# Eight-core macaron layer: gate products per block, held outputs in rounds 0 and 1, another handover order, y stored by tiles from SyncE

## Chip, cores and metric

One Trainium2 chip, 8 cores, one batch element on each, no traffic between them. The metric is the device time of the slowest core in microseconds (us).

## What is computed

For each of 8 batch elements (T = 2048 tokens, D = 1024) three parts follow one another on x:

```python
x = x + 0.5 * ffn(layernorm(x))     # part 0
x = x + gla(layernorm(x))           # gated linear attention
x = x + 0.5 * ffn(layernorm(x))     # part 1, the same weights
```

```python
# ffn (H=8 heads, E=8 experts, P=128)
gate_v = top2_gate(x, sel_v_w); gate_o = top2_gate(x, sel_o_w)   # sigmoid, top 2 of 8, normalised
v   = sum_e gate_v[e] * (x @ v_w[h, e])
ctx = softmax(q k^T / sqrt(P)) @ v                               # per head, 2048 x 2048
out = sum_h sum_e (gate_o[h, e] * ctx[h]) @ o_w[h, e]
# gla: q, k, v projections, cumlogsumexp over keys, a recurrent 128x128 state per head,
# rms norm, low-rank gate silu(x @ Wg1.T @ Wg2.T), output projection Wo
```

## The kernel before

Every engine has a program written out by hand in order; semaphores (`Signal`, `wait_ge`) tie them. A `wait_ge` on a count that the same engine has waited for already is left out (lines 48 to 51).

**A feed-forward part (`ffn(f)`, f = 0 or 1).** There are 32 slots (NSL), slot n being head n // 4 and quarter n % 4 of 512 query tokens. A slot has 16 rounds, one per tile of 128 keys. In round t2 PE issues the scores of round t2 + 2 (one 128x512 matmul, banks 4 and 5 in turn), then the groups that `slot_groups` placed in this round, then the context of round t2 (4 matmuls of 129 columns into the accumulator PBT). ACT makes the exponential of each score tile (line 1032). A group is 8 matmuls of 512 columns: values of the next head ("v"), its queries and keys ("q", "k"), or an output group ("o", n, j), with tile j // 2 of the slot and half j % 2 of the model width. "turn" is 4 transposes of the slot's context.

**Output of a slot.** ACT copies context and sums out of PBT in round 2 of the next slot (`keep_context`), PE turns the context (`turn_context`, line 680), DVE multiplies it by the gates of the 8 experts (`gated_context`, lines 1274 to 1287: four products, one per block of 128 tokens, into GCTX, named ARN in the trace), and PE runs 8 output groups on it. Block tl is read by groups 2 tl and 2 tl + 1. DVE adds each group to X (`out_add`, line 1294). The gates come by a broadcast DMA (line 1007) that ACT issues in round 8.

**Head 7 (slots 28 to 31)** has no work of a next head to fill the rounds. Five of the 8 groups of slot n - 1 run in slot n, the last three (o5, o6, o7) are held for slot n + 1. The PSUM banks of the groups go round by 4, in slot 31 by 3 (`bank_numbers`). In slot 31 of part 0 the steps of `NORM_AHEAD` start the layernorm of the attention: s = statistics, v = variance, h = shift (DVE, line 1161), t = 8 transposes (PE, line 622), p = copy into XN (DVE, line 1166). t0 to t3 all use bank 3. ACT normalises tiles 0 to 3 after the exponentials of rounds 5, 7, 9, 12 (line 958) and makes the deviations in rounds 2 and 14. On DVE the steps of one round stand behind the output add of that round.

**Handover** (part 0 to attention). HAND_PE, HAND_DVE and HAND_ACT are the orders by hand: o, O = output groups of slots 30 and 31, T/c = turn and gate products, t/n/p = layernorm tiles, s, v, h, d = statistics, variance, shift, deviation, g = low-rank gate group (PE) and its copy (DVE, line 1391), k, q, v = first keys, queries, values, e = copy of the values, l, i = logarithm and inverse. `q` on ACT is the Silu of the queries (line 1094), which frees banks 0 and 1. ACT may normalise tile i only once tile i - 2 is turned (three buffers). Attention then begins with two gate matmuls (banks 0 and 1) and `chunk_scores` (transposes of line 823).

**End of part 1.** `final_groups`: o5, o6, o7 of slot 30, the turn of slot 31 (bank 4), its 8 groups. After that ACT issues the 16 stores of y, each 128 x 1024 f32, as their tiles are done, and waits for all. SyncE (`sp_program`) only loads half of x at the start.

Of the kernel before, what the change touches and what calls it, by code (L numbers as in the profile page):

```python
# [13 lines left out]
D = 1024  # L14
H = 8
E = 8
NT = 16
# [87 lines left out]
NSL = H * 4  # L105
# [7 lines left out]
def lead_groups():  # L113
# [3 lines left out]

NORM_AHEAD = {
    NSL - 2: ((7, "s0"), (9, "s1"), (11, "s2"), (13, "s3"), (15, "v0")),
    NSL - 1: ((3, "h0"), (5, "s4"), (7, "s5"), (8, "t0"), (9, "p0"), (9, "s6"), (10, "t1"), (11, "p1"),  # L120
              (11, "s7"), (12, "t2"), (12, "v1"), (13, "p2"), (14, "t3"), (15, "p3")),
}

# [1 line left out]
def slot_groups(n):  # L125


    h, q4 = n // 4, n % 4
    if n == 0:
        placed = []  # L130
        for t2 in range(NT):
            h0, i = (0, t2 + 2) if t2 + 2 < NT else (1, t2 + 2 - NT)
            placed += [(t2, ("v", h0, i, 0)), (t2, ("v", h0, i, 1))]
            if t2 < 6:
                placed.append((t2, ("gate", t2 + 2)))
            if t2 in (6, 10):
                placed.append((t2, ("gate", "om1" if t2 == 6 else "om2")))
            if t2 >= 14:
                placed.append((t2, ("gt", t2 - 14)))
        return placed  # L140
    ahead, close = [], []
    if h + 1 < H:
        if n in (1, 2):
            ahead = [("v", 1, i, eg) for i in range(7 * n - 5, 7 * n + 2) for eg in range(2)]
        elif q4 < 3:
            ahead = [("v", h + 1, i, eg) for i in range((0, 5, 10)[q4], (5, 10, 16)[q4])
                     for eg in range(2)]
        else:
            ahead = [("k", h + 1, g) for g in range(4)] + [("q", h + 1, g) for g in range(3)]
            close = [("q", h + 1, 3)]  # L150
    out = [("o", n - 1, j) for j in range(8)] if n > 0 else []
    if not ahead:
        held = [("o", n - 2, j) for j in range(5, 8)] if n > NSL - 4 else []
        placed = list(zip((0, 1, 3), held)) + list(zip((6, 8, 10, 12, 14), out))
    else:
        lead = ahead[:{1: 12, 2: 9}.get(n, 6)]
        rest = ahead[len(lead):]
        groups = list(lead)
        for j in range(max(len(out), len(rest))):
            groups += out[j:j + 1] + rest[j:j + 1]  # L160
        groups += close
        placed = [(k * 16 // len(groups), group) for k, group in enumerate(groups)]
    if n > 0:
        at = 7 if n == 1 else 1
        placed = ([p for p in placed if p[0] < at] + [(at, ("turn", n - 1))] + [p for p in placed if p[0] >= at])
    if n == 1:
        placed += [(2, ("gt", 2)), (3, ("gt", 3)), (3, ("twos", 1))]
    for at, step in NORM_AHEAD.get(n, ()):
        placed.append((at, ("ln", step)))
    return sorted(placed, key=lambda p: p[0])  # L170


def final_groups():
    for j in range(5, 8):
        yield ("o", NSL - 2, j)
    yield ("turn", NSL - 1)
    for j in range(8):
        yield ("o", NSL - 1, j)


def bank_numbers():

    banks = {}
    turn = 0
    for n, group in ([(0, g) for k in range(4) for g in prologue_groups(k)] + [(0, g) for g in lead_groups()]
                     + [(n, g) for n in range(NSL) for _, g in slot_groups(n)]):
        if group[0] not in ("twos", "gate", "ln"):
            banks[group] = turn
            turn = (turn + 1) % (4 if n < NSL - 1 else 3)
    for group in final_groups():  # L190
        if group[0] == "turn":
            banks[group] = 4
        elif group[1] == NSL - 1:
            banks[group] = 2 + group[2] % 2
        else:
            banks[group] = group[2] % 2
    return banks
# [13 lines left out]
HAND_PE = ("o5 o6 T0 o7 O0 g0 O1 k0 O2 k1 O3 t4 O4 q0 t5 O5 q1 t6 O6 t7 O7 t8 v0 t9 v1 t10 g1 t11 g2 "  # L211
           "t12 t13 t14 t15 g3").split()
HAND_DVE = ("h1 o5 o6 c o7 s8 O0 g0 s9 O1 s10 O2 s11 v2 O3 k0 p4 O4 s12 k1 p5 O5 h2 s13 p6 O6 s14 p7 O7 "
            "s15 v3 p8 h3 p9 p10 e0 g1 p11 e1 q0 q1 g2 p12 p13 p14 p15 g3").split()
HAND_ACT = ("n4 n5 n6 k0 k1 n7 l0 l1 i0 i1 d2 n8 n9 n10 d3 n11 n12 q n13 n14 n15").split()


def build_program():
# [16 lines left out]
    y = nc.dram_tensor("y", [128, NT * D], F32, kind="ExternalOutput")  # L235
# [3 lines left out]
    def sb(name, part, free, dt):  # L239
        return stk.enter_context(nc.sbuf_tensor(name, [part, free], dt))  # L240
# [4 lines left out]
    with stk:  # L245
        X = sb("X", 128, NT * D, F32)
# [4 lines left out]
        QKW = sb("QKW", 128, 2048, BF16)  # L251
# [26 lines left out]
        G1 = KH  # L278
# [110 lines left out]
        def FHQ(f, h, q4):  # L389
            return (f * H + h) * 4 + q4  # L390
# [43 lines left out]
        BA = PSB[0:2]  # L434
        BSC = PSB[2:4]
        BO = PSB[4:6]
# [35 lines left out]
        def SUMS(n):  # L472
            return LNS[:, 48 + 4 * (n % 2):52 + 4 * (n % 2)]

        def RC(n):
            return RCS[:, 4 * (n % 3):4 * (n % 3) + 4]
# [13 lines left out]
        def SL(f, n):  # L490
            return f * NSL + n
# [4 lines left out]
        def sp_program(e):  # L496
            sp = Engine(e)

            def load_x(i):
                S.x_in[i].on(sp.e.dma_start(X[:, i * D:(i + 1) * D], din["x"].ap()[:, i * D:(i + 1) * D]))  # L500

            load_x(1)
            load_x(3)
            for p in range(len(P.all)):
                if p == P.last(("fsel", 0)):
                    for i in range(9, NT, 2):
                        load_x(i)


        def pool_program(e):  # L510
# [89 lines left out]
        def pe_program(e):  # L600
            pe = Engine(e)
            freed = {}

            def weights_landed(last):

                for k in range(4):
                    pe.wait_ge(S.landed[k], (last - k + 3) // 4)

            def mm(out, lhsT, rhs, start, stop):
                return pe.e.matmul(out, lhsT, rhs, start=start, stop=stop, skip_group_check=True)  # L610
# [278 lines left out]
            def low_rank_group(g):  # L889
                weights_landed(P.last("wg1"))  # L890
                pe.wait_ge(S.ln_xn, NT + 4 * g + 4)
                pe.wait_bank(freed, g % 2)
                for dc in range(ND):
                    last = mm(BA[g % 2], QKW[:, dc * 128:(dc + 1) * 128],
                              XN[:, dc * T + g * 512:dc * T + (g + 1) * 512], dc == 0, dc == ND - 1)
                S.g1_ps.on(last)
                freed[g % 2] = (S.g1_ev, g + 1)

            def handover():
                for step in HAND_PE:  # L900
# [51 lines left out]
        def act_program(e):  # L952
            act = Engine(e)
# [114 lines left out]
            def handover():  # L1068
                for step in HAND_ACT:
                    kind, k = step[0], int(step[1:] or 0)  # L1070
                    if kind == "n":
                        normalize_tile(1, k)
                    elif kind == "d":
                        deviation(1, k)
                    elif kind == "k":
                        key_exponential(0, k)
                    elif kind == "l":
                        key_logarithm(0, k)
                    elif kind == "i":
                        key_inverse(0, k)  # L1080
                    else:
                        queries(0)
# [39 lines left out]
            handover()  # L1122
            gla()
            ffn(1)
            for i in range(NT):
                q4, tl = i // 4, i % 4
                act.wait_ge(S.o_ev, FHQ(1, H - 1, q4) * 8 + tl * 2 + 2)
                S.y_out.on(act.e.dma_start(y.ap()[:, i * D:(i + 1) * D], X[:, i * D:(i + 1) * D]))
            act.wait_ge(S.y_out, NT)


        def dve_program(e):
            dve = Engine(e)
            v = dve.e
# [139 lines left out]
            def gated_context(f, n):  # L1274
                m = SL(f, n)
                dve.wait_ge(S.sums, m + 1)
                S.rc.on(v.reciprocal(RC(n), SUMS(n)))
                dve.wait_ge(S.tt_ps, m + 1)
                dve.wait_ge(S.gbc, m + 1)
                dve.wait_ge(S.o_ps, m * 8)  # L1280
                turned = PSB[BANK["turn", n]].bitcast(BF16)
                for tl in range(4):
                    c = slice(tl * 128, (tl + 1) * 128)
                    S.gctx.on(v.tensor_tensor(  # L1284
                        GCTX.rearrange("p (x t) -> p x t", x=E)[:, :, c],
                        turned[:, c].rearrange("p (o t) -> p o t", o=1).to_broadcast([128, E, 128]),
                        GBC.rearrange("p (x t) -> p x t", x=E)[:, :, c], ALU.mult))
# [100 lines left out]

            def evict_low_rank(g):
                dve.wait_ge(S.g1_ps, g + 1)  # L1390
                S.g1_ev.on(v.tensor_copy(G1[:, g * 512:(g + 1) * 512], BA[g % 2]))

            def handover():
                S.gnws.on(v.tensor_scalar(GNWS, GNW[:, :], SCALE_GLA, None, ALU.mult))
# [140 lines left out]
```

## Time and profile before

| | us |
|---|---|
| median of 3 runs | 3022.56 |
| lowest, highest | 2884.76, 3328.6 |
| profiled execution | 2883.38 |
| its span, slowest core | 2881.7 |
| its span, fastest core | 2877.8 |

The page gives an engine's busy time as a share of the span. A row of a timeline has the start in us from the span's start, the duration, the engine, the line, the operation, output and inputs, the count merged into the row and in brackets how long the engine was idle before it and what released it. The duration of 8 matmuls, 1.89, includes the tail of the last; the next instruction follows 1.73 after the start.

### The profile page before, as it was taken

The numbers are of one execution on the slowest core, as the hardware profiler recorded it, in microseconds if no ns is written. First come the engines' busy times: TensorE is split into PE (matmuls) and PEld (weight loads), VectorE is DVE, ScalarE is ACT, GpSimd is POOL, SyncE is SP. The second block draws the span as 40 slices with busy tenths as digits, with TensorE's granted clock in tenths as the row PEclk, the third lists the DMA queues.
The fourth block names the chain that finished last, engine by engine and source line by source line (L and its number), as shares of the span: only waits on it lengthen the run. The fifth ranks groups of instructions, "written<-read, shape, count | busy, mean of one in ns | idle before, by whom it ended". The sixth has DMA issues, their size and how long they took to land.

```text
span 2881.7 us, 51267 instructions; the slowest of 8 cores (2877.8 to 2881.7 us)
## 1 busy us (share of the span) xinstructions
PE 2812.9 (98%) x17548; PEld 1476.6 (51%) x17548; DVE 1581.5 (55%) x3894; ACT 873.8 (30%) x1491; POOL 400.1 (14%) x666
## 2 busy tenths in 40 slices
PE   6999999999999999998999999999999999999998
PEld 5445555555555555545665544555555555555554
DVE  5864545454554545456776685454545455554533
ACT  4122222222222222345663412222222222222232
POOL 2311111111111010310201031111111111100000
PEclk8999999999999999999999999999999999999999
DMA  9263343343423230630313124323233232322134
GB/s 179 26 98 52 59 67 59 59 67 59 63 46 58 50 59 30 101 68 1 41 21 41 21 35 89 67 45 67 59 61 65 59 67 59 49 51 49 34 70 147
DMA packets 147658, 172.77 MB, mean 60 GB/s; under 512 B 61904, under 2 KB 135120, under 8 KB 139216
## 3 DMA queue, kind: packets, MB, share of 16 engines
q0 software_dynamic: 132224, 84.98, 24.9%
q10 hardware_dynamic: 14320, 81.37, 8.1%
q1 hardware_dynamic: 864, 3.15, 0.4%
q8 instruction: 150, 2.46, 0.3%
q14 instruction: 100, 0.82, 0.1%
HBM read 245.47 MB, written 8.91 MB: 88 GB/s over the span
## 4 chain that ended last, share of the span: by engine, by line
PE 93%; DVE 3%; issue 2%; DMA 1%; ACT 1%; ACTq 0%; DVEq 0%; POOL 0%; POOLq 0%
PE psp L610 75%; PE pbt L610 8%; PE psb L610 8%; DMA X<-x 1%; PE psp L680 0%; PE pbt L622 0%; DVE ARN L1441 0%; ACT QH L1094 0%; DVE ARN L1284 0%; DVE XN L1166 0%; DVE VACC L1270 0%; DVE VACC L1145 0%; DVE VACC L1146 0%; ACT VH L958 0%; DVE VH L1356 0%
## 5 line engine op out<-in xcount | busy, mean ns | idle before, releaser
L1294 DVE SCALAR_TENSOR_TENSOR X<-psp,RCS,X 128x512 f32<-128x512 f32 x512 | 382.8, 749 | 666.4 <-PE psp L610 666.0
L1032 ACT ACTIVATE CTXH<-psb 128x512 bf16<-128x512 f32 x512 | 305.3, 598 | 844.1 <-PE psb L610 843.8
L1032 ACT ACTIVATE EXPT<-psb 128x512 bf16<-128x512 f32 x512 | 304.8, 597 | 826.6 <-PE psb L610 825.6
L610 PE MATMUL psp<-WB,ARN 128*128 128x512 bf16 x1792 | 420.1, 380 | 3.7 <-DVE ARN L1284 2.9
L1270 DVE SCALAR_TENSOR_TENSOR VACC<-psp,GTM,VACC 128x128 f32<-128x128 f32 x1536 | 420.1, 342 | 2.7 <-DVE VACC L1270 2.2
L610 PE MATMUL psp<-WA,XN 128*128 128x512 bf16 (+1 forms) x2048 | 415.6, 352 | 2.4 <-DVE VACC L1270 2.3
L610 PE MATMUL psp<-ARN 128*128 128x512 bf16 x1536 | 364.0, 380 | 1.3 <-DVE ARN L1284 1.3
L1267 DVE TENSOR_SCALAR VACC<-psp,GTM 128x128 f32<-128x128 f32 x512 | 173.8, 347 | 304.1 <-PE psp L610 293.1
L610 PE MATMUL psp<-WB,XN 128*128 128x512 bf16 x1280 | 299.1, 379 | 1.3 <-DVE VACC L1270 1.3
L610 PE MATMUL psp<-ARN,XN 128*128 128x512 bf16 x1280 | 297.8, 379 | 1.2 <-DVE VACC L1270 1.0
L610 PEld LDWEIGHTS psp<-WA,XN 128*128 128x128 bf16 x2048 | 198.6, 98 | 171.0 <-issue 4.5
L610 PEld LDWEIGHTS psp<-WB,ARN 128*128 128x128 bf16 x1792 | 175.0, 98 | 196.0 <-issue 8.1
L610 PE MATMUL psp<-XN,QKW 128*128 128x512 bf16 x1056 | 253.3, 384 | 6.3 <-ACT QH L1094 4.3
L610 PE MATMUL psp<-WA,ARN 128*128 128x512 bf16 x1024 | 241.9, 379 | 0.0
L610 PEld LDWEIGHTS psp<-ARN 128*128 128x128 bf16 x1536 | 150.0, 98 | 163.1 <-issue 3.7
L610 PE MATMUL psb<-QH,U 128*128 128x512 bf16 x512 | 194.3, 379 | 6.0 <-ACT CTXH L1032 5.7
L610 PEld LDWEIGHTS psp<-ARN,XN 128*128 128x128 bf16 x1280 | 124.5, 98 | 136.6 <-issue 3.2
L610 PE MATMUL psb<-QH,KH 128*128 128x512 bf16 x512 | 193.8, 379 | 0.0
L610 PEld LDWEIGHTS psp<-WB,XN 128*128 128x128 bf16 x1280 | 124.5, 98 | 134.9 <-issue 2.8
L1284 DVE TENSOR_TENSOR ARN<-psp,ARN 128x1024 bf16<-128x1024 bf16 x248 | 153.1, 680 | 27.8 <-PE psp L610 25.0
L610 PEld LDWEIGHTS psp<-XN,QKW 128*128 128x128 bf16 x1056 | 102.9, 99 | 115.0 <-issue 11.2
L610 PEld LDWEIGHTS psp<-WA,ARN 128*128 128x128 bf16 x1024 | 100.2, 98 | 107.6
(158 smaller groups left out, 2539.8 us busy)
## 6 DMA issues: line engine op xcount, KB each, us to landing
ARN<-gsc ACTq DMA_DIRECT2D x64, 1024.0 KB, 5.9
WA<-fv POOLq DMA_DIRECT2D x96, 128.0 KB, 4.2
WB<-fo POOLq DMA_DIRECT2D x96, 128.0 KB, 4.2
ARN<-fo POOLq DMA_DIRECT2D x96, 128.0 KB, 4.1
ARN<-fv POOLq DMA_DIRECT2D x80, 128.0 KB, 4.6
WB<-fv POOLq DMA_DIRECT2D x80, 128.0 KB, 4.2
WA<-fo POOLq DMA_DIRECT2D x64, 128.0 KB, 4.3
y<-X ACTq DMA_DIRECT2D x16, 512.0 KB, 6.2
```

The source lines that it names most:

```text
L610: return pe.e.matmul(out, lhsT, rhs, start=start, stop=stop, skip_group_check=True)
L1032: S.es.on(act.e.activation(ES(r), BS[r % 2], AF.Exp, scale=SCALE_FFN))
L1267: S.vacc.on(v.tensor_scalar(vacc[eg], part, gcol, None, ALU.mult))
L1270: S.vacc.on(v.scalar_tensor_tensor(vacc[eg], part, gcol, vacc[eg], ALU.mult, ALU.add))
L1284: S.gctx.on(v.tensor_tensor(GCTX.rearrange("p (x t) -> p x t", x=E)[:, :, c], turned[:, c].rearrange("p (o t) -> p o t", o=1).to_broadcast ...
L1294: S.o_ev.on(v.scalar_tensor_tensor(x, PSB[BANK["o", n, j]], RC(n)[:, j // 2:j // 2 + 1], x, ALU.mult, ALU.add))
```

## The change

- `gated_context`: the wait for all output groups of the slot before (`o_ps >= m * 8`) becomes one per block: block tl waits for groups 2 tl and 2 tl + 1 of that slot.
- Head 7: the held groups go to rounds 0, 0, 1 (before 0, 1, 3), the five groups of the slot before to rounds 3, 6, 9, 11, 14 (before 6, 8, 10, 12, 14).
- `final_groups`: the turn of slot 31 stands before o7.
- h0 in round 2 of slot 31 instead of 3.
- The low-rank groups of the handover and their copies use banks 4 and 5 (BO) instead of 0 and 1 (BA).
- HAND_DVE: h3 ahead of p8, g1 after e1, the query products q0, q1 after p15. HAND_ACT: n11 ahead of d3, q last.
- y: SyncE stores tile by tile as soon as the adds are done, of the last tile the first half; ACT stores the last half.

```diff
 NORM_AHEAD = {
-    NSL - 1: ((3, "h0"), (5, "s4"), (7, "s5"), (8, "t0"), (9, "p0"), (9, "s6"), (10, "t1"), (11, "p1"),
+    NSL - 1: ((2, "h0"), (5, "s4"), (7, "s5"), (8, "t0"), (9, "p0"), (9, "s6"), (10, "t1"), (11, "p1"),
               (11, "s7"), (12, "t2"), (12, "v1"), (13, "p2"), (14, "t3"), (15, "p3")),
@@ slot_groups
         held = [("o", n - 2, j) for j in range(5, 8)] if n > NSL - 4 else []
-        placed = list(zip((0, 1, 3), held)) + list(zip((6, 8, 10, 12, 14), out))
+        placed = list(zip((0, 0, 1), held)) + list(zip((3, 6, 9, 11, 14), out))
@@ final_groups
-    for j in range(5, 8):
+    for j in range(5, 7):
         yield ("o", NSL - 2, j)
     yield ("turn", NSL - 1)
+    yield ("o", NSL - 2, 7)
     for j in range(8):
         yield ("o", NSL - 1, j)
@@
-            "s15 v3 p8 h3 p9 p10 e0 g1 p11 e1 q0 q1 g2 p12 p13 p14 p15 g3").split()
-HAND_ACT = ("n4 n5 n6 k0 k1 n7 l0 l1 i0 i1 d2 n8 n9 n10 d3 n11 n12 q n13 n14 n15").split()
+            "s15 v3 h3 p8 p9 p10 e0 p11 e1 g1 g2 p12 p13 p14 p15 q0 q1 g3").split()
+HAND_ACT = ("n4 n5 n6 k0 k1 n7 l0 l1 i0 i1 d2 n8 n9 n10 n11 d3 n12 n13 n14 n15 q").split()
@@ sp_program
+            for i in range(NT):
+                q4, tl = i // 4, i % 4
+                end = (i + 1) * D - (512 if i == NT - 1 else 0)
+                sp.wait_ge(S.o_ev, FHQ(1, H - 1, q4) * 8 + tl * 2 + (2 if i < NT - 1 else 1))
+                S.y_out.on(sp.e.dma_start(y.ap()[:, i * D:end], X[:, i * D:end]))
@@ low_rank_group (and evict_low_rank likewise)
-                pe.wait_bank(freed, g % 2)
+                pe.wait_bank(freed, 4 + g % 2)
-                    last = mm(BA[g % 2], QKW[:, dc * 128:(dc + 1) * 128],
+                    last = mm(BO[g % 2], QKW[:, dc * 128:(dc + 1) * 128],
-                freed[g % 2] = (S.g1_ev, g + 1)
+                freed[4 + g % 2] = (S.g1_ev, g + 1)
@@ act_program
-            for i in range(NT):
-                q4, tl = i // 4, i % 4
-                act.wait_ge(S.o_ev, FHQ(1, H - 1, q4) * 8 + tl * 2 + 2)
-                S.y_out.on(act.e.dma_start(y.ap()[:, i * D:(i + 1) * D], X[:, i * D:(i + 1) * D]))
-            act.wait_ge(S.y_out, NT)
+            act.wait_ge(S.o_ev, FHQ(1, H - 1, 3) * 8 + 8)
+            half = slice(NT * D - 512, NT * D)
+            S.y_out.on(act.e.dma_start(y.ap()[:, half], X[:, half]))
+            act.wait_ge(S.y_out, NT + 1)
@@ gated_context
-                dve.wait_ge(S.o_ps, m * 8)
                 turned = PSB[BANK["turn", n]].bitcast(BF16)
                 for tl in range(4):
                     c = slice(tl * 128, (tl + 1) * 128)
+                    dve.wait_ge(S.o_ps, m * 8 - 6 + 2 * tl)
```

## Rows read from the trace of the kernel before

**Rows 1.** The page, busy us, share of the span, instructions.
```profile
PE 2812.9 (98%) x17548; PEld 1476.6 (51%) x17548; DVE 1581.5 (55%) x3894; ACT 873.8 (30%) x1491; POOL 400.1 (14%) x666
```

**Rows 2.** Stretches: length, busy PE, PEld, DVE, ACT, POOL, clock, DMA share, GB/s.
```profile
1318.70:1339.30 20.60, 12.91 (x74) 6.38 (x75) 9.08 (x15) 8.95 (x9) 0.00 (x0) 0.75 0.00 1
...
2856.10:2878.00 21.90, 19.60 (x96) 8.82 (x93) 11.34 (x17) 0.67 (x2) 0.00 (x0) 1.00 0.97 346
```

**Rows 3.** Timeline of PE, part 0, slot 29: held group, then three rounds.
```profile
1215.12 1.89 PE L610 MATMUL psp<-WB,ARN 128*128 128x512 bf16 x8
1216.84 0.39 PE L610 MATMUL pbt<-U,CTXH 128*128 128x129 bf16 x4
...
1217.73 0.39 PE L610 MATMUL pbt<-U,EXPT 128*128 128x129 bf16 x4
1218.29 0.38 PE L610 MATMUL psb<-QH,U 128*128 128x512 bf16 x1 [0.17 <-ACT CTXH L1032]
```

**Rows 4.** Timeline, part 1, slot 28: turn, gate products, first output.
```profile
2774.37 0.39 PE L680 MATMUL psp<-IDT,GOTM 128*128 128x128 bf16 x4
...
2774.93 2.48 DVE L1284 TENSOR_TENSOR ARN<-psp,ARN 128x1024 bf16<-128x1024 bf16 x4 [1.24 <-PE psp L680]
...
2775.37 0.38 PE L610 MATMUL psb<-QH,U 128*128 128x512 bf16 x1
...
2777.49 1.89 PE L610 MATMUL psp<-ARN 128*128 128x512 bf16 x8
```

**Rows 5.** Timeline of PE, part 1, slot 31: first output.
```profile
2843.74 1.89 PE L610 MATMUL psp<-WB,ARN 128*128 128x512 bf16 x8 [1.08 <-DVE ARN L1284]
```

**Rows 6.** Timelines of PE and ACT, part 0, slot 31: around round 6.
```profile
1261.20 0.39 PE L610 MATMUL pbt<-U,EXPT 128*128 128x129 bf16 x4
1266.47 0.59 PE L610 MATMUL psb<-QH,U 128*128 128x512 bf16 x1 [4.88 <-ACT CTXH L1032]
...
1270.01 0.39 PE L610 MATMUL pbt<-U,CTXH 128*128 128x129 bf16 x4
...
1264.60 1.24 ACT L958 ACTIVATE VH<-X,VACC 128x1024 bf16<-128x1024 f32 x1 [4.88 <-DVE VACC L1161]
```

**Rows 7.** Timeline of DVE, part 0, slot 31: a copy into XN, an output add.
```profile
1276.62 0.68 DVE L1166 COPY XN<-psp 128x1024 bf16<-128x1024 bf16 x1
...
1279.02 0.75 DVE L1294 SCALAR_TENSOR_TENSOR X<-psp,RCS,X 128x512 f32<-128x512 f32 x1 [0.21 <-PE psp L610]
```

**Rows 8.** Timelines of PE and DVE, handover: o7, first output, add of o6.
```profile
1286.17 1.89 PE L610 MATMUL psp<-ARN 128*128 128x512 bf16 x8
1289.01 1.89 PE L610 MATMUL psp<-ARN 128*128 128x512 bf16 x8 [0.94 <-DVE ARN L1284]
...
1286.22 0.75 DVE L1294 SCALAR_TENSOR_TENSOR X<-psp,RCS,X 128x512 f32<-128x512 f32 x1 [0.98 <-PE psp L610]
```

**Rows 9.** Timelines of PE, ACT and DVE, handover: t10, g1, g2, g3, chunk scores.
```profile
1318.74 0.61 PE L622 MATMUL pbt<-IDT,GTM 128*128 128x128 bf16 x8 [0.77 <-DVE XN L1166]
1323.62 3.57 PE L610 MATMUL psp<-XN,QKW 128*128 128x512 bf16 x8 [4.28 <-ACT QH L1094]
...
1328.92 1.89 PE L610 MATMUL psp<-XN,QKW 128*128 128x512 bf16 x8 [0.94 <-DVE XN L1166]
...
1334.60 3.56 PE L610 MATMUL psp<-XN,QKW 128*128 128x512 bf16 x8 [1.05 <-DVE XN L1166]
...
1339.32 0.61 PE L823 MATMUL pbt<-IDT,EXPT 128*128 128x128 bf16 x8
...
1321.10 1.28 ACT L1094 ACT_TABLE_LOAD   x1
...
1318.67 0.17 DVE L1161 SCALAR_TENSOR_TENSOR VACC<-VACC 128x4 f32<-128x4 f32 x1
```

**Rows 10.** Timeline of PE, end of part 1: the last 8 groups.
```profile
2863.17 13.97 PE L610 MATMUL psp<-WB,ARN 128*128 128x512 bf16 x64 [1.44 <-DVE ARN L1284]
```

**Rows 11.** Tile y: from issue to landing of the 16 stores.
```profile
DMA to landing us min/median/max: 3.0/6.2/7.9
```

More of the change, by code:

```diff
@@ L1390, in evict_low_rank @@
                 dve.wait_ge(S.g1_ps, g + 1)
-                S.g1_ev.on(v.tensor_copy(G1[:, g * 512:(g + 1) * 512], BA[g % 2]))
+                S.g1_ev.on(v.tensor_copy(G1[:, g * 512:(g + 1) * 512], BO[g % 2]))
             def handover():
```

## Prediction

> **What bounds the kernel now.** I read the cores first (2877.8 to 2881.7 us, so there is one time to explain), then the busy line of the page: TensorE (PE) is busy 98% of the span, DVE 55%, ACT 30% [rows 1]. So a microsecond counts only if PE is idle in it or runs at the lower clock. Next I read who PE waits for, in stretches of time. Nearly nothing is lost in the steady heads; the waits lie at the start, in the last four slots of head 7 of each part, in the handover and at the end. The edit touches the last three. The stretches view shows the worst piece: in the 20.60 us from 1318.70 PE is busy 12.91 and the granted clock is 0.75; in the last 21.90 us the DMA engines are 97% busy with the y stores [rows 2]. Then I read the timelines of PE, DVE and ACT at each wait. The losses that this edit can reach sum to about 24 us (C 6.6, E 12, the rest 5), 0.8% of the time.
>
> **Prices used throughout.** From one output group to the next instruction is 1.73 us (8 matmuls); a score and a context cost 0.22 each, so a round without a group is 0.44 of PE, while ACT needs 0.6 for its exponential. PE may be two scores ahead. So two rounds between groups are free, and three are not: the third score comes 0.56 after the context before it instead of 0.22, a loss of 0.34 [rows 3]. A result takes about 0.17 to reach the next engine (the turn's transposes end at 2774.76, the gate products start at 2774.93); the four products take 2.48, 0.62 each [rows 4].
>
> **A. Rounds 3, 6, 9, 11, 14 instead of 6, 8, 10, 12, 14.** Before, slots 29 to 31 have one three-round gap (held group at 3, output at 6). After, 3 to 6, 6 to 9 and 11 to 14 are such gaps: two more, 0.68 per slot. Slots 29 and 30 in both parts: 4 x 0.68 = +2.7. Slot 31 of part 1 has no scores in rounds 14 and 15, so one more gap: +0.3. Slot 28 had five rounds without a group after the turn: from turn to first output 3.12 where the work is 2.44, a loss of 0.68 [rows 4]. After, the score at 2775.37 is late by 0.11, the output then waits 0.2 for the first product (2774.93 + 0.62 + 0.17), and three gaps cost 1.02: 1.3, so +0.6 in each part, +1.3. Together **+4.3**. The lower bound is 0, if ACT gets ahead while the two held groups run; the upper is this.
>
> **B. The bank in slot 31, part 1.** Banks there go round by three, so before the first output took the turn's bank and waited for all four products: it starts at 2843.74 after a wait of 1.08 and 0.15 more [rows 5]. After, it takes the bank of o6, whose sum is made before the products: **-1.2**.
>
> **C. Slot 31, part 0.** A ring of waits stops PE for 4.88 us: ACT stands at the first normalised tile, which waits for the shift h0; DVE has that behind the gate products, and these wait for the held group of round 3; the next scores wait for ACT. Afterwards the clock is low. The context of 1270.01 would have come at 1261.20 + 0.23 + 0.22 + 1.73 = 1263.38, so 6.6 are lost [rows 6]. After, three products need only the turn, o7 runs right behind it, and h0 comes 4 us after the turn; by the same prices one score (round 6) waits 0.3. But a new thing is late. The transposes t1 and t2 share one bank with the copies p0 and p1 before them. On DVE, out-add o2 now precedes p0 (both in round 9) and o3 precedes p1 (round 11); before, outputs in 8, 10, 12 stood behind them. So t1 stands 0.27 + 0.67 + 0.68 + 0.14 = 1.76 behind the end of the group where 0.45 of other work lies between (copy and add in [rows 7]): 1.3, twice. Loss after 2.9, so **-3.7**. Bounds: 0 and 1.3 each for the two waits.
>
> **D. Handover, first output.** It starts at 1289.01 instead of 1287.90, since the products waited for o7 [rows 8]. After, DVE begins once o6 is added and RC made (1286.22 + 0.67 + 0.17 = 1287.06), the first is out at 1287.7, the fourth waits for o7 and ends by 1289.6, where g0, now on the turn's bank, needs it: **-1.1**. All DVE work behind it comes as much earlier.
>
> **E. Handover, low-rank groups.** g1 waits 4.28 us for bank 1, that is for the Silu of the queries, which ACT does behind d3, n11, n12 and a table load of 1.28; then PE runs at low clock. g3 does too (3.56 for 8 matmuls), and a gate group waits 0.73 for g3's copy [rows 9]. On banks 4 and 5 nothing of that stands before g1. In the clock of before: h3 still comes at 1318.67 (variance v3 is bound by DVE), p8 now follows it, so t10 moves from 1318.74 to 1319.6. g1 1320.05 (was 1323.62), t11 1321.8, p11 done 1323.3, g2 1323.5 (was 1328.92), t12 and t13 to 1326.1. ACT makes n15 1326.0 to 1327.2, since it needs t12's end and takes 1.24; t15 1327.5, p14 and p15 to 1329.05, g3 1329.2 (was 1334.60). ACT's table load and Silu end at 1329.6, under g3. I take g3 at the low clock, as its neighbourhood is as thin as before; the next transposes come 4.0 behind it instead of 4.72 (the 0.73 is gone): 1333.2 against 1339.32, **-6.1**. Bounds: g3 at full clock -7.8; g1 and t11 at low clock (+2.1) -4.0.
>
> **F. The last head's end.** The first of 8 last outputs waits 1.44, in all 1.6 behind the turn [rows 10]. With o7 between turn and output the products are ready 0.1 before it is free: **-1.6**.
>
> **G. y.** The last store lands at best 3.0 after its issue [rows 11]. It is halved to 256 KB; at the 346 GB/s of the stretch [rows 2] half a tile is 0.76 us less. Bounds: 0, and half of 3.0 (1.5). I take **-0.7**, nearer the rate. The Trainium skill (DMA: Bandwidth & Descriptors, on the fixed cost per transfer) says that some 2 us of a transfer do not depend on its size; by that only the bytes' share shrinks, and the sum stays; scaling the whole landing would make it 0.8 lower. The early stores move 15 tiles from a burst behind ACT to SP, where nothing else is queued by then. They fall into slots where the DMA share is 0.15; 16 tiles add 1.5 us each over 90 us, so the gate broadcast, wanted some 12 us after its issue, keeps its slack. Cost 0, and one tile's 1.5 if that cover is gone.
>
> In other slots the block waits cost nothing: DVE has already waited for all those groups at its out-adds, so no new wait is issued.
>
> **Sum.** 4.3 - 1.2 - 3.7 - 1.1 - 6.1 - 1.6 - 0.7 = -10.1. The profiled execution took 2883.38 (span 2881.7): **2873.3 us**. The median of the runs shown, 3022.56, is 4.8% higher than that execution, the lowest, 2884.76, is 0.05% higher; my number is for an execution like the profiled one.
>
> **Rivals.**
> - *The gaps cost nothing and t1, t2 do not wait* (ACT and DVE have slack while two held groups run). For it: ACT idles 1.5 us per group. Against: the 0.34 and the order of DVE's list are fixed. It gives -10.1 - 4.3 - 2.6 = -17.0: 2866.4.
> - *The handover keeps its pace.* g1's wait goes, but the ring n13, t13, p13 to n15, t15, p15 sets g3 as before and only the 0.73 is won. For it: before g3 PE waited for copies of XN, not for Silu. Against: n12 to n15 start 4 us earlier without the Silu before them. E is -0.7: 2878.7.
> - *Slower: the clock.* If the two new waits of C and the 1.6 before t10 bring TensorE to its lower level, all PE work behind them doubles: in slot 31 t1 to t3, two outputs, scores and contexts, about 6.6; in the handover t10, g1, t11, g2, 4.3. That is +10.9, so 2884.2, just slower than before; it decides once 10.1 us of work are doubled. For it: low clock at g3 after waits of 0.65 and about 1.05 (3.56 for its 8 matmuls, [rows 9]). Against: full clock after 0.94 (1328.92) and after 1.44 [rows 9, 10]. The Trainium skill (TensorE: Matmul & The Clock Gate, Part 1) states that the slow clock is the default and activity lifts it, which speaks for this rival; the trace agrees as to the 3.57 us of g1 behind 4.28 idle.
> - *The change does not do what it says in the slots* because the products still wait: excluded, as o_ps of o5 and o6 is past when they start.
>
> **Numbers.** Forecast 0.55 (2869 to 2877), free gaps 0.15, pace kept 0.17, clock 0.13. The range 2864 to 2885 takes in all but the outer ends of the first and last rival. About 2% (58 us) is what a measurement of this kernel can tell from no change; every case lies well within it: 0.98, with 0.01 on either side.
>
> **What would show it.** C: no 5 us wait near 1261, but two of about 1.3 on XN or the bank before t1 and t2. A: score waits of 0.17 twice as often or more in the last slots, each with 0.34 of delay. B, F: no wait on ARN at 2843 and 2863. E: g1 right behind t10, the Silu after n15, clock well over 0.75. G: y issues from SP between 2800 and 2880. I am wrong if the handover's g3 does not move by 4 us or more, or if low-clock groups appear in slot 31.

## The result and the profile after

| | before | changed |
|---|---|---|
| median of 6 executions | 2998.23 | 3067.05 |
| lowest, highest | 2883.88, 3328.6 | 2869.95, 3335.32 |
| executions at the higher clock | 2883.88 to 2884.76 | 2869.95 to 2870.70 |
| ratio of these | | 0.9952, 95% interval 0.993 to 0.9973 |

In four of the six executions before and three of the six after, the cores of one die or of both stood at a lower granted clock (0.857 against 0.995 in the changed kernel's first profile) and took 3 to 16% longer, so each median of six depends on how low that clock was, and the times given with the runs below are medians of the other executions.

The range of 2864 to 2885 missed the median, 3067.05, by 182 us, though it holds every execution of the third row. Among these the kernel is 0.48% faster (2884.32 to 2870.52), where the forecast was 2873.3 / 2883.38 = 0.9965, that is 0.35%: within 2%, as forecast.

The profile shown from here on is of the run of the changed kernel named e5 below (2865.7 to 2869.4 us on its cores). Its page, answering to [rows 1]:

```profile
PE 2808.0 (98%) x17548; PEld 1476.0 (51%) x17548; DVE 1581.0 (55%) x3894; ACT 874.5 (30%) x1491; POOL 399.9 (14%) x666
```

What PE waited for between 1200 and 1350 us, each line with us in total, times, longest:

```profile
PE psp L628 <- DVE XN L1171: 2.3, 2, 1.2
PE pbt L628 <- DVE XN L1171: 2.3, 2, 1.6
PE psb L616 <- DVE XN L1171: 2.1, 2, 1.1
PE psb L616 <- ACT CTXH L1038: 1.0, 6, 0.2
PE psb L616 <- ACT EXPT L1038: 0.5, 3, 0.2
```

No wait over 1.64 us is left: the 4.88 of [rows 6] and the 4.28 of [rows 9] are gone. Since the distance between two like instructions repeats from core to core within about 0.1 us where the clock is alike, I compare stages: a stage goes from one turn of a context (the transposes of line 680, now 686) to the next, and its length is the difference of their starts in the timeline. Median of the 8 cores; "like for like" takes out the 1.73 us of each output group that now stands on the other side of a turn:

| stage | before | changed, like for like | difference | forecast |
|---|---|---|---|---|
| slots 28, 29, 30, part 0 | 18.35, 21.99, 21.50 | 19.07, 22.13, 22.14 | +1.5 | +2.0 |
| slot 31, part 0 | 30.16 | 26.52 | -3.6 | -3.7 |
| handover, to the chunk scores | 51.72 | 44.14 | -7.6 | -7.2 |
| slots 28, 29, 30, part 1 | 18.35, 21.98, 21.57 | 19.10, 22.13, 22.14 | +1.5 | +2.0 |
| slot 31, part 1 | 25.07 | 24.15 | -0.9 | -0.9 |
| last turn to the end | 21.54 | 17.46 | -4.1 | -2.3 |

The differences sum to -13.2, the time fell by 13.8. Between them lie 1432.5 to 1435.1 us of attention and heads that no edit touches and that vary by 2 us between cores of the same execution, so an agreement of the two within 1 us is partly chance.

**Rounds (A).** Part 0, slot 28, in the timeline of PE, answering to [rows 3, 4]:

```profile
1198.51 0.39 PE L616 MATMUL pbt<-U,EXPT 128*128 128x129 bf16 x4
1199.07 0.38 PE L616 MATMUL psb<-QH,U 128*128 128x512 bf16 x1 [0.17 <-ACT CTXH L1038]
...
1201.89 0.39 PE L616 MATMUL pbt<-U,EXPT 128*128 128x129 bf16 x4
1202.45 0.38 PE L616 MATMUL psb<-QH,U 128*128 128x512 bf16 x1 [0.17 <-ACT EXPT L1038]
```

The score of each third round comes 0.56 after the context before it instead of 0.22, and there are now three such gaps in a slot.

**Slot 31 of part 0 (C)**, PE, answering to [rows 6]; then **the handover (E)**, answering to [rows 9]:

```profile
1264.91 0.39 PE L616 MATMUL pbt<-U,EXPT 128*128 128x129 bf16 x4
1265.47 0.38 PE L616 MATMUL psb<-QH,U 128*128 128x512 bf16 x1 [0.17 <-ACT CTXH L1038]
...
1272.68 0.61 PE L628 MATMUL psp<-IDT,GTM 128*128 128x128 bf16 x8 [1.16 <-DVE XN L1171]
...
1277.06 0.61 PE L628 MATMUL psp<-IDT,GTM 128*128 128x128 bf16 x8 [1.16 <-DVE XN L1171]
...
1316.73 0.61 PE L628 MATMUL pbt<-IDT,GTM 128*128 128x128 bf16 x8 [1.64 <-DVE XN L1171]
1317.18 1.89 PE L616 MATMUL psb<-XN,QKW 128*128 128x512 bf16 x8
1318.90 0.61 PE L628 MATMUL pbt<-IDT,GTM 128*128 128x128 bf16 x8
1320.57 1.89 PE L616 MATMUL psb<-XN,QKW 128*128 128x512 bf16 x8 [1.05 <-DVE XN L1171]
...
1326.25 1.89 PE L616 MATMUL psb<-XN,QKW 128*128 128x512 bf16 x8 [1.05 <-DVE XN L1171]
1327.98 0.59 PE L616 MATMUL psp<-KH,QKW 128*128 128x512 bf16 x2
1328.41 0.61 PE L829 MATMUL pbt<-IDT,EXPT 128*128 128x128 bf16 x8
```

The long wait has become a delay of 0.34 (0.56 instead of 0.22, 0.17 of it idle), and in its place stand the two forecast waits of t1 and t2. In the handover g1 follows t10 at once; t10 waits 1.64 for p8, which stands behind h3; and all three low-rank groups run at full clock (1.89, before 3.57 and 3.56 for g1 and g3); of the eight cores one still has g3 at 3.42. Two stretches answering to [rows 2], of the handover and of the end, with the same columns:

```profile
1314.50:1328.20 13.70, 9.30 (x80) 5.50 (x78) 9.42 (x17) 7.74 (x9) 0.00 (x0) 1.00 0.01 1
2843.00:2869.00 26.00, 22.26 (x118) 10.51 (x116) 11.89 (x18) 1.75 (x4) 0.00 (x0) 1.00 0.36 142
```

The granted clock of the handover is 1.00 (before 0.75), and the DMA engines are busy 36% of the last stretch (before 97%).

**The end (F, G)**, answering to [rows 10, 11]. PE's last instructions:

```profile
2849.33 0.39 PE L686 MATMUL psb<-IDT,GOTM 128*128 128x128 bf16 x4
2849.56 15.70 PE L616 MATMUL psp<-WB,ARN 128*128 128x512 bf16 x72
```

The stores of y: issues, duration in ns (min/median/max), first and last start, landing:

```profile
L513 SPq DMA_DIRECT2D y<-X x16: 332/332/347, 2793.4 to 2864.5; - x16
L1133 ACTq DMA_DIRECT2D y<-X x1: 344/344/344, 2866.2 to 2866.2; - x1
...
DMA to landing us min/median/max: 2.0/2.9/5.0
```

Nine groups run without a wait, and the median landing is 2.9, before 6.2.

### The profile page after: what moved, and what is told of

Same layout as the page of the kernel before. It is cut to its first block, busy times and chain, and to the rows that moved or that the text cites. A ratio compares the mean times of both kernels' runs of the same rounds, so it can differ in the third digit from the quotient of the medians.

```text
span 3261.7 us, 51278 instructions; the slowest of 8 cores (2866.4 to 3261.7 us)
## 1 busy us (share of the span) xinstructions
PE 3215.3 (99%) x17548; PEld 1605.9 (49%) x17548; DVE 1587.8 (49%) x3894; ACT 877.2 (27%) x1491; POOL 401.5 (12%) x666
## 4 chain that ended last, share of the span: by engine, by line
PE 97%; DVE 1%; DMA 1%; issue 1%; ACT 0%; ACTq 0%; DVEq 0%
PE psp L616 79%; PE psb L616 9%; PE pbt L616 8%; DMA X<-x 1%; PE pbt L628 1%; PE psp L686 0%; PE pbt L829 0%; DVE XN L1171 0%; DVE VACC L1150 0%; DVE VACC L1151 0%; ACT CTXH L1038 0%; ACT VH L964 0%; ACTq L1123 0%; ACT EXPT L1038 0%; PE psp L628 0%
## 5 line engine op out<-in xcount | busy, mean ns | idle before, releaser
L616 PE MATMUL psp<-WA,XN 128*128 128x512 bf16 (+1 forms) x2048 | 488.0, 396 | 0.9 <-DVE VACC L1275 0.9
L616 PE MATMUL psp<-WB,ARN 128*128 128x512 bf16 x1792 | 480.1, 421 | 0.9 <-ACT QH L984 0.8
L616 PE MATMUL psp<-ARN 128*128 128x512 bf16 x1536 | 411.0, 417 | 0.1
L616 PE MATMUL psp<-ARN,XN 128*128 128x512 bf16 x1280 | 341.7, 420 | 0.0
L616 PE MATMUL psp<-WB,XN 128*128 128x512 bf16 x1280 | 335.9, 413 | 0.9 <-DVE VACC L1275 0.9
L616 PEld LDWEIGHTS psp<-WA,XN 128*128 128x128 bf16 x2048 | 218.4, 107 | 215.1 <-issue 178.0
L616 PE MATMUL psp<-XN,QKW 128*128 128x512 bf16 x1024 | 275.9, 419 | 0.0
L616 PE MATMUL psp<-WA,ARN 128*128 128x512 bf16 x1024 | 267.7, 409 | 0.0
L616 PE MATMUL psb<-QH,U 128*128 128x512 bf16 x512 | 212.1, 414 | 2.2 <-ACT CTXH L1038 1.2
L616 PE MATMUL psb<-QH,KH 128*128 128x512 bf16 x512 | 213.6, 418 | 0.0
```

## The experiments

"Changed" is e5, 2870.29 us (2870.28 at lowest); the ratios are to the kernel before. Differences of stages are within one profile each; differences of times between runs carry the 2 us of the untouched stretch.

**The changed kernel again.**

> The changed kernel once more, beside the two that change its stores. Expected by every theory: 2869.5 to 2871 us, and the same stretches as on the four undisturbed cores of its first profile: 20.85, 22.13, 22.14 for slots 28 to 30, 24.80 for slot 31 of part 0, 44.15 for the handover, 20.70 for slot 31 of part 1, and 19.2 to 20.4 from the last turn to the end of the span.

2870.29 us, 0.9951 (0.9934 to 0.9969). Stages 20.80, 22.13, 22.14, 24.79, 44.14, 20.70 and 19.2 to 20.1: as expected. One core took 45.83 in the handover.

**The handover: banks, lists, or what runs ahead?**

```diff
# e1: changed kernel
-HAND_DVE = "... s15 v3 h3 p8 p9 p10 e0 p11 e1 g1 g2 p12 p13 p14 p15 q0 q1 g3"
+HAND_DVE = "... s15 v3 p8 h3 p9 p10 e0 g1 p11 e1 q0 q1 g2 p12 p13 p14 p15 g3"
-HAND_ACT = "... n10 n11 d3 n12 n13 n14 n15 q"
+HAND_ACT = "... n10 d3 n11 n12 q n13 n14 n15"
-                    last = mm(BO[g % 2], QKW[...      # and its wait, and evict_low_rank
+                    last = mm(BA[g % 2], QKW[...
```

> The changed kernel with the handover of before: low-rank groups and their copies back on banks 0 and 1, the DVE and ACT lists as before. The handover stretch (turn of the last slot's context in the handover to the first transposes of the chunk scores) takes 51.6 or 53.4 us on the cores of the kernel before and 44.15 us on those of the changed one. Theory (the banks and lists carry most of the gain): the wait of 4.28 us on the Silu is back in front of g1 and the stretch takes 50.5 to 52.5, about 1.1 less than before since the gate products no longer wait for o7; the time goes up by 6.5 to 8.5 us against the changed kernel. Rival (the gain comes from what runs ahead of the handover, earlier held groups and layernorm steps): the stretch stays under 47.

2875.30 us, 0.997 (0.9959 to 0.9982). The stretch is 50.07 to 50.41 on seven cores, 52.34 on one; 44.14 with the new handover. So E is worth 6.1 at equal clock and what runs ahead of it, D above all, 1.5 (51.72 to 50.2). The time differs by 5.0, less than the 6.5 to 8.5 expected: I had reckoned from the cores of before with a group at low clock (53.4), and what is left of the gap is within the 2 us by which the untouched stretch varies.

```diff
# e2: kernel before
-                    last = mm(BA[g % 2], QKW[...      # and its wait, and evict_low_rank
+                    last = mm(BO[g % 2], QKW[...
```

> The kernel before with one edit: the low-rank groups and their copies on banks 4 and 5, lists as before, so that the Silu of the queries still stands ahead of the normalisation of tiles 13 to 15 on ACT. Theory (the bank was the wait): no wait on the Silu ahead of g1, TensorE keeps its full clock, the handover stretch takes 44 to 46.5 us and the time falls by 6 to 9 us against the kernel before. Rival (the order of the lists is what matters, the Silu and its table load of 1.28 us in front of the last three tiles only shift the wait to g3): the stretch takes 49 us or more.

2876.89 us, 0.9978 (0.9967 to 0.9989): 6.6 less than before. The stretch is 44.95 to 45.13 on five cores, 46.6 on three. The rival, 49 or more, fell: the bank was the wait. Adding D's 1.5 to the 6.7 gives 43.5, where the changed kernel has 44.14, so the new lists win nothing in sum. The core at 44.95 shows why the Silu in ACT's list hardly hurts, only t15 waits for it (the second row):

```profile
1326.16 0.61 PE L622 MATMUL pbt<-IDT,GTM 128*128 128x128 bf16 x8 [0.65 <-DVE XN L1166]
1327.12 0.61 PE L622 MATMUL pbt<-IDT,VH 128*128 128x128 bf16 x8 [0.36 <-ACT VH L958]
```

**Slot 31 of part 0.**

```diff
# e4: changed kernel
-    NSL - 1: (... (8, "t0"), (9, "p0"), (9, "s6"), (10, "t1"), (11, "p1"),
+    NSL - 1: (... (8, "t0"), (8, "p0"), (9, "s6"), (10, "t1"), (10, "p1"),
```

> The changed kernel with the copies p0 and p1 in rounds 8 and 10 of slot 31 of part 0 (not 9 and 11), so that on DVE they stand ahead of the adds of the outputs of rounds 9 and 11. Theory (t1 and t2 wait for a copy that stands behind an add): both waits of 1.16 us on XN go, and the stretch from the turn in slot 31 to the turn in the handover falls from 24.8 to 22.3 to 22.9 us; the last exponential may be later than the work ahead of its context and give back up to 0.5. Rival (the waits are set by ACT's exponentials, which have the same pace): the stretch stays within 0.4 of 24.8.

2867.77 us, 0.9946 (0.9928 to 0.9963); the stage is 22.48 on all cores, 2.3 less: both waits go and nothing is given back. In the view of who PE waits for only the score waits are left there:

```profile
PE psp L616 <- ACT CTXH L1038: 0.4, 1, 0.4
PE psb L616 <- ACT CTXH L1038: 0.2, 1, 0.2
```

```diff
# e12: changed kernel
-    NSL - 1: ((2, "h0"), ...
+    NSL - 1: ((3, "h0"), ...
```

> The changed kernel with the shift h0 back in round 3 of slot 31, where it stands behind the add of the output of that round. Theory (ACT's first normalised tile waits for h0, and the scores of round 6 wait for ACT): h0 comes 2 us later, the wait ahead of the output of round 6 grows from 0.38 to about 2.3, and the stretch from turn to turn in slot 31 of part 0 from 24.80 to 26.3 to 26.8. Rival (the new place of the held groups alone took the ring apart): it stays at 24.8 to 25.1.

The stage is 26.52 on all cores, 1.73 more; the lowest time is 2870.61, and 0.9982 (0.9948 to 1.0015) is too wide to tell. The wait in front of round 6 is back as foreseen:

```profile
1264.32 0.39 PE L616 MATMUL pbt<-U,EXPT 128*128 128x129 bf16 x4
1266.61 0.38 PE L616 MATMUL psb<-QH,U 128*128 128x512 bf16 x1 [1.90 <-ACT CTXH L1038]
```

**The waits per block alone.**

```diff
# e11: kernel before
-                dve.wait_ge(S.o_ps, m * 8)
                 for tl in range(4):
+                    dve.wait_ge(S.o_ps, m * 8 - 6 + 2 * tl)
```

> The kernel before with the waits per block alone. Theory: the first three products no longer wait for o7, so the handover stretch falls by 1.1 us (from 51.6 or 53.4); in slot 31 of part 0 the shift h0 still stands behind the fourth product and the add of o7, so the stretch from turn to turn stays at 30 to 31.5; slots 28 to 30 keep 18.35, 21.98 and 21.5 less up to 0.5 in slot 29, whose first output waited for the products. Rival (the waits alone break the ring in slot 31): that stretch falls below 27.

2877.69 us, 0.998 (0.9967 to 0.9992). The handover falls by 1.1 where the clock is alike (50.6 against 51.7), as expected. But my theory for slot 31 missed: the stage falls from 30.16 to 28.5, on two cores to 26.82. The fourth product ends 0.8 behind o7 instead of 2.6, so PE waits 3.09 instead of 4.88; the 26.82 belong to the two cores that keep full clock behind this wait. The up to 0.5 expected of slot 29 did not come either: it keeps 21.98. The bank wait of slot 31 in part 1 goes by this edit alone: 25.07 to 23.84.

**The placement.**

```diff
# e3: changed kernel
-        placed = list(zip((0, 0, 1), held)) + list(zip((3, 6, 9, 11, 14), out))
+        last = n == NSL - 1
+        placed = (list(zip((0, 0, 1) if last else (0, 1, 3), held))
+                  + list(zip((3, 6, 9, 11, 14) if last else (6, 8, 10, 12, 14), out)))
```

> The changed kernel, but slots 28 to 30 of both parts have the rounds of before (held 0, 1, 3, outputs 6, 8, 10, 12, 14); only slot 31 keeps the new ones. Theory (each third round between two groups costs 0.34 us on TensorE): turn to turn 18.35, 21.5 and 21.5 us for slots 28, 29 and 30, against 19.1, 22.1 and 22.15 with the new rounds (19.1 is 20.85 less the 1.73 of the held group that moved ahead of the turn), so the time falls by 2.5 to 3.5 us against the changed kernel. Rival (the new rounds are free, ACT catches up behind the two held groups): no difference beyond 0.5 us.

2866.34 us (executions of 2865.52, 2866.34 and 2869.17), 0.9942 (0.9925 to 0.996), against 2870.29: 4.0 less, where 2.5 to 3.5 was expected. Its profiled execution took 3281.16 us and is not comparable, so the stages are read from the next kernel, which has the same rounds: 18.35, 21.98 and 21.47 like for like, against 19.07, 22.13 and 22.14.

**All three improvements.** e3's and e4's edits, and `v3 p8 h3` for `v3 h3 p8`.

> The changed kernel with three edits at once: the old rounds in slots 28 to 30, p0 and p1 ahead of the adds in slot 31, and p8 ahead of h3 in the handover on DVE (h3 waits for ACT's deviation anyway, and t10 waits for p8). By the prices measured so far: slots 28 to 30 give 3.1 us (0.77, 0.14 and 0.64 in each part), the copies 2.3, and p8 up to 0.9 in the handover stretch (from 44.15 to 43.2 or 43.8). Together 5.5 to 6.3 less than the changed kernel: 2864 to 2865 us. Rival (the earlier t1 and t2 only move the wait to the last exponential, and the handover is paced by the ring of three buffers): 3.5 us or less.

2863.50 us, 0.9928 (0.991 to 0.9946): 6.8 less than the changed kernel, 20.6 less than before. Stages: slots 28 to 30 -1.5 in each part, slot 31 of part 0 22.48, handover 43.26 (-0.88). The prices add up: 3.0 + 2.3 + 0.9 = 6.2. It beats both kernels.

**The end.**

```diff
# e6: changed kernel; e7 likewise, but the loop of stores in sp_program, whole tiles
-  sp: stores of 15 tiles and a half, act: the last half
+            for i in range(NT):
+                act.wait_ge(S.o_ev, FHQ(1, H - 1, i // 4) * 8 + (i % 4) * 2 + 2)
+                S.y_out.on(act.e.dma_start(y.ap()[:, i * D:(i + 1) * D], X[:, i * D:(i + 1) * D]))
```

> The changed kernel with the 16 stores of y as before: all issued by ACT after its last exponential, whole tiles. Theory (the stores come as a burst of 12 tiles in which the 16 DMA engines are 97% busy, and the last tile stands behind them): from the last turn to the end of the span 21.0 to 22.5 us on the median core, against 19.5 with the stores from SyncE, so the time rises by 1 to 2.5 us. Rival (my forecast: only the halving of the last tile counts): 20.1 to 20.4, time up by 0.7. Rival (nothing of it counts): within 0.3.

2874.09 us, 0.9962 (0.9949 to 0.9976): 3.8 more. From the last turn to the end it takes 22.9 to 23.8, median 23.4, against 19.2: more than even the theory gave. The stores, answering to [rows 11]:

```profile
L1129 ACTq DMA_DIRECT2D y<-X x16: 338/1195/1211, 2845.5 to 2865.4; - x16
...
DMA to landing us min/median/max: 2.8/6.4/8.3
```

The last is issued at 2865.4 and the span ends at 2871.9, 6.5 later (6.1 to 6.9 on the eight cores); in the changed kernel 3.2 later (2866.2 to 2869.4) on this slowest core and 2.3 on six of the eight. ACT takes 1.2 us to issue a store here, but that is not the delay: the last store is issued 16.9 us after the turn in both kernels. From 2850 to 2869 the DMA engines are busy all of the time, at 339 to 359 GB/s.

> The changed kernel with all 16 stores from SyncE in whole tiles, so that the last one is 512 KB and not 256. Forecast (bytes at 346 GB/s count): the last store lands 0.76 us later, the stretch from the last turn to the end grows by 0.7 to 0.8 on the median core. Rival (the landing is nearly all fixed cost, the gain was the burst that went): by less than 0.3.

2870.70 us, 0.9953 (0.9935 to 0.9971). The stretch is 19.74 to 20.74, median 20.1, against 19.2: 0.9. On the cores with the shortest end it is 0.6 (19.75 against 19.18), as the shortest landing is 2.6 and not 2.0. The forecast of the bytes, 0.76, lies between, and the rival, under 0.3, fell. The last store is issued here by SyncE and not by ACT, so the 0.6 to 0.9 is of size and issuer together. The times cannot resolve it.

```diff
# e9: kernel before + the sp loop and ACT's last half of the change, nothing else
# e10: kernel before + waits per block and
     for j in range(5, 7):
         yield ("o", NSL - 2, j)
     yield ("turn", NSL - 1)
+    yield ("o", NSL - 2, 7)
```

> The kernel before with one edit, the stores of y from SyncE as in the changed kernel. From the last turn to the end of the span it takes 20.4 to 22.6 us before, 21.5 on the median core. Theory (after the change's earlier outputs the burst of stores is the bound, and before it nearly was): 19.0 to 19.3, which is 15.65 of TensorE behind the turn plus the 3.4 that the changed kernel has behind its last matmul, so the time falls by 2 to 3 us. Rival (my forecast, 0.7 for the halved last store alone): 20.7 to 20.9.

2881.50 us, 0.9992 (0.9981 to 1.0002); the stretch is 19.11 to 19.91, median 19.2, which is 2.3 less than 21.54. The theory held, and my 0.7 was too small.

> The kernel before with the waits per block and the last turn ahead of o7, and the stores of y still from ACT. The wait of 1.44 us ahead of the last eight groups goes in either theory. Theory (the burst of stores ends the kernel, so work that ends earlier in front of it wins nothing): from the last turn to the end 22.9 to 23.8 us, as in the run with stores from ACT, which is the 21.5 of before plus the 1.73 of o7 that now stands behind the turn; the only gain is about 1.1 us in the handover, from 51.6 or 53.4 to 50.5 or 52.3. Rival (my forecast: 1.6 us at the end whatever the stores do): 21.6 at the end, 2.7 less in all.

2878.41 us, 0.9982 (0.9972 to 0.9992). The last nine groups run without a wait, as in the changed kernel:

```profile
2852.88 0.39 PE L681 MATMUL psb<-IDT,GOTM 128*128 128x128 bf16 x4
2853.10 15.70 PE L611 MATMUL psp<-WB,ARN 128*128 128x512 bf16 x72
```

Yet the stretch takes 22.6 to 23.9, median 23.0, which like for like is 21.3 against 21.54. The 1.6 us that PE no longer waits are worth 0.2 while the burst of stores stands. The last store is indeed issued earlier, 16.8 after the turn with o7 behind it where 16.7 + 1.73 would be as before, but the span then ends 5.7 to 7.1 after that issue and not 3.6 to 5.9. In time e10 is no faster than e11 (2878.41 against 2877.69), which has the block waits without the moved turn.

## Why the prediction was right and wrong

- **The number.** The measured median, 3067.05, lies outside the range. The step of the prediction that failed is "my number is for an execution like the profiled one": the median of before, 3022.56, stood 4.8% above that execution, and neither the sum nor the range nor the chances had a term for it. The edit does not bring this, since the kernel before has the same spread (2883.88 to 3328.6). For executions like the profiled one the sum was -10.1 where -13.8 came; the step mis-sized there is the price of the early stores (F and G: -2.3, measured -4.1), with a smaller error in A.
- **A.** Right in kind: 0.34 per third round. In size +3.0 for slots 28 to 30 and not +4.0. Slots 28 and 30 are right within 0.15; slot 29 gained 0.5 back that I had left standing, since its first output no longer starts 0.5 late (idle 0.37 before). The waits per block do not explain this, for e11 keeps 21.98 and the 0.37. The rounds do: e8, with block waits and the old rounds, has 21.98 and 0.36 again. What that wait is for stays open; the profile names a product, a weight DMA or nothing as its end, from core to core. The rival of free gaps fell with e3 and e8.
- **B.** Right in size (-1.2), but the other bank was not needed for it: the waits per block alone bring it (e11), as with them the turn's bank is free in time.
- **C.** Right: -3.6 for -3.7, the waits of t1 and t2 1.16 and 1.16 for 1.3, and e4 takes out 2.3. e11 and e12 divide it: the waits per block give 1.7 (3.3 where the clock stays high), h0 in round 2 another 1.7, and the early held groups 0.2, net of the 2.3 that their new waits cost (28.5 in e11 against 26.52 + 1.73 in e12).
- **D, E.** -7.6 for -7.2. The chain was right: t10 to g3 was forecast 9.6 (1319.6 to 1329.2) and is 9.5 (1316.73 to 1326.25). The rival "keeps its pace" fell. Two errors cancel: the sum counted from a core that ran g3 at low clock (53.4; five of eight cores had 51.7, and the other two of 53.4 had the low clock in g2), and it kept g3 at low clock after, which seven of eight cores do not. On the core that I had read the gain is 9.2. That the lists help was wrong: e2.
- **F, G.** The step mis-sized is the 0.7 of G; together they gave 4.1 and not 2.3. I priced F as PE time and the gain of the early stores at nothing. The row that I had before me, DMA 97% busy over the last 21.90 us [rows 2], was the bound: ten tiles are done when ACT comes to the stores, and all 16 go out behind that. e9 shows -2.3 for the stores alone, e10 shows -0.2 for F alone, both together -4.1: what F saves on PE counts only once the stores are early. The half tile, with its issuer, is 0.6 to 0.9 of it (e7), near the 0.76. The shortest landings, 2.0 for 256 KB (e5) and 2.6 for 512 KB (e7), leave an estimated 1.4 us that does not depend on the size, less than the 2 that the prediction cites; as the sum went by the bytes alone, it does not change.
- **The clock rival** did not come: in slot 31 the next 8 matmuls behind either 1.16 wait take 1.89, which is full clock.

## What to carry to other kernels

Where the last transfers are in a burst, look at the busy share of the DMA engines ahead of any compute wait near the end: shortening compute there wins nothing until the transfers start earlier. A wait on a shared buffer (a bank that another engine frees late in its own list) is mended by another buffer before any reordering; here two free banks gave the whole gain of E, and the reordered lists none. When rounds are moved, walk through the neighbour's fixed list too: the two copies that fell behind the adds cost 2.3 us and a change of two numbers gave it back.

## What was not expected of the hardware

- Low clock is not a function of the gap alone. In the kernel before g3, behind the same waits (0.65, then 1.05), takes 3.56 on one core and 1.89 on four others; with block waits alone a wait of 3.09 is followed by 8 matmuls of 2.98 to 3.39 on six cores and of 1.89 on two. It moves a stage by 1.7 us, so a gain of this size needs several cores.
- Stores issued one after the other by ACT landed after a median of 6.4 us (e6), the same bytes from SyncE, spread out, after 2.9 (e5), and the last one of the burst ended the span 6.5 us behind its issue. No run spreads the stores from ACT, so the part of the issuer and that of the burst are not separated; that the DMA engines are busy all of the time in e6 speaks for the burst.
